# Transposing spread inverses and finishing tile 1 first, behind the attention of an eight-core kernel

## The chip, the cores and the metric

The kernel runs on the 8 cores of one Trainium2 chip, one of the eight sequences of the batch on each, with no traffic between them. A time is device microseconds (us) of the slowest core, from a run's start to its end. An engine's name in the profile is PE for TensorE's matmuls and PEld for its weight loads, DVE for VectorE, ACT for ScalarE, POOL for GpSimd, SP for SyncE, which issues all transfers.

## The reference

For each sequence (256 rows of 128 numbers, float32):

```python
x = x + xattn(layernorm(x), ctx, ctx, mask)    # 16 heads of 8 numbers, softmax over 256 keys
x = x + ffn(layernorm(x))                      # 4 experts of 2730, the best 2 mixed by softmax

# xattn
q, k, v = proj(query, wq, bq), proj(ctx, wk, bk), proj(ctx, wv, bv)
scores = where(mask == 0, -inf, q @ k.T / sqrt(8))
out = (softmax(scores) @ v) @ wo.T + bo

# ffn
weights = softmax of the two largest of x @ router_w, zero for the others
hidden = silu(x @ gate_w + gate_b) * (x @ up_w + up_b)
mixed = sum over experts of weights * (hidden @ down_w + down_b)
```

## The kernel before

Each core works through one sequence as two row tiles of 128 (tile 0 and tile 1, `qt` in the code). Attention runs over 8 units: unit u is four heads of one tile, units 0 to 3 of tile 0, units 4 to 7 of tile 1. Of each unit TensorE makes the scores (`score`, L775), VectorE the negated maximum of each row (L524), ScalarE the exponentials (L347); TensorE transposes the probabilities (`transpose_probs`, L787), VectorE and ScalarE copy one half each (`half0`, L535; `half1`, L359), and TensorE multiplies them with the values (`weigh_values`, L803), in four products of 32 columns side by side. All engines have a queue of their own and work in the order in which the program lists their instructions; semaphores with counts join them. The order in TensorE's list is written out by hand.

Behind the last exponential (unit 7's) there are two ways to the attention's output.

The first is for units 0 to 5 (all of tile 0, half the heads of tile 1). The values weighted by the probabilities, with the sum of the probabilities beside them, lie with heads along the partitions. VectorE copies them (`copy_ov`, L539, into `ov`), TensorE transposes them (`transpose_ov`, L819: four transpositions for tile 0, two for tile 1), VectorE divides by the sums (`divide`, L546 and L548, into `onat`), TensorE transposes again (`transpose_o`, L825), and a copy brings the outcome into `oT`: VectorE's for tile 0 (L587), ScalarE's for tile 1 (L390).

The second is for the last two units, 6 and 7 (`DIRECT = 2`). Their sums come from the exponentials themselves (`probsum`). VectorE inverts them (`invert_sums`, L559, into `rsum`: 4 numbers per row and unit), TensorE spreads each inverse over the 32 rows of its head by a product whose stationary operand repeats it (`spread_inverses`, L812: four products per unit, each of 32 columns), ScalarE copies the spread inverses (L387), and VectorE multiplies the weighted values by them (`divide_direct`, L555, into `odiv`).

Then TensorE adds up each tile in a PSUM bank: the residual (`add_residual`, L832), the product of `oT` with the output weights (`project_out`, L837; 128 rows deep for tile 0, 64 for tile 1), and for tile 1 two products of `odiv` (`project_direct`, L842). Tile 0 is finished first; the semaphore `s_wo` counts finished tiles. VectorE takes each tile's statistics for the second layer norm (L447, L451, L455) in the order 0, 1, GpSimd raises the variance to -1/2 (L254), VectorE normalises (L459), TensorE transposes (L846), ScalarE makes the rounded copy `xhi` (L367). In the meantime ScalarE loads the table of its next function (L391) and TensorE does eight products of a constant that nobody reads (`keep_warm`, L733).

The feed-forward part needs `xhi` of both tiles. It is 44 steps of weights, each with products for gate and up (L906, L907, L909) and, three steps later, down (L926, L927, L933), and keeps TensorE busy to the end.

Of the kernel before, what the change touches and what calls it, by code (L numbers as in the profile page):

```python
# [7 lines left out]
ACT = mybir.ActivationFunctionType  # L8
# [5 lines left out]
P = 128  # L14
B, S, D = 8, 256, 128
HEADS, DK = 16, 8
VW = 32
QT = S // P
G = 4
HG = HEADS // G  # L20
UNITS = QT * G
# [19 lines left out]
DIRECT = 2  # L41
# [7 lines left out]
def need(engine, sem, value):  # L49

    if value > 0:
        engine.wait_ge(sem, value)


def program(nc, x, ctxT, mask, wts, wo_heads, bv, bo, consts, wpair, wlast, biases, dbT, router, shares, out):
    ctx = ExitStack()
    with ctx:
        def sb(name, shape, dt=F32):
            return ctx.enter_context(nc.sbuf_tensor(name, shape, dt))

        def sem(name):
            return ctx.enter_context(nc.semaphore(name))
# [3 lines left out]
        ident = cst[:, C_ID:C_ID + P]  # L66
# [19 lines left out]
        qhead = sb("qhead", [P, G, HG, S], F32R)  # L86
        vaug = sb("vaug", [P, QT, HEADS, VW])
        probsum, rsum = sb("probsum", [P, DIRECT, HG]), sb("rsum", [P, DIRECT, HG])
        turn = sb("turn", [P, UNITS])
        negtop = [sb(f"negtop{r}", [P, HG]) for r in range(4)]  # L90
        prob = [sb(f"prob{r}", [P, HG, S]) for r in range(2)]
# [3 lines left out]
        onat, oT = sb("onat", [P, QT, P]), sb("oT", [P, S])  # L95
# [33 lines left out]
        inverse_bank, value_bank = bank[3], [bank[4], bank[0]]  # L129
        o_bank, oT_bank, wo_bank = ovb, ovb, [bank[2], bank[5]]  # L130
# [3 lines left out]
        def routing(at, *shape):  # L134
# [19 lines left out]
        s_proj, s_v, s_vaug = sem("qk_projected"), sem("v_projected"), sem("values_made")  # L154
        s_qkhi, s_pack = sem("qk_low_rows_rounded"), sem("qk_packed")
        s_late, s_late_lo, s_late_pack = sem("late_projected"), sem("late_low_rows_rounded"), sem("late_packed")
        s_warm = sem("warm_set")
        s_qhd, s_qhp = sem("qhead_made_vector"), sem("qhead_made_pool")
        s_mb, s_xb = sem("maskb_made"), sem("bias_added")
        s_sc, s_top, s_exp, s_pt = sem("scores_done"), sem("top_made"), sem("probs_made"), sem("probs_transposed")  # L160
# [1 line left out]
        s_ov, s_ovt, s_rden, s_onat = sem("ov_copied"), sem("ov_transposed"), sem("rden_made"), sem("onat_made")  # L162
        s_rsum, s_spread_r, s_inv, s_od = (sem("last_sums_inverted"), sem("inverses_spread"), sem("inverses_copied"),
                                           sem("last_units_divided"))
        s_ot, s_oT0, s_oT1 = sem("o_transposed"), sem("oT_copied_vector"), sem("oT_copied_scalar")
        s_wo, s_x1 = sem("wo_done"), sem("x1_made")
        s_stat2, s_var2, s_rstd2, s_xn2 = sem("stats2_made"), sem("variance2_made"), sem("rstd2_made"), sem("xn2_made")
        s_xt, s_x1t, s_xhi, s_xlo, s_acc0 = (sem("xn2_transposed"), sem("x1_transposed"), sem("xhi_made"), sem("xlo_made"),
# [21 lines left out]
        def packed(n, g):  # L190

            return PROJ.index((n, g)) + 1

        def width(n, g):

            return P if (n, g) == (0, 0) else S
# [46 lines left out]
        def _(pool):  # L243
# [26 lines left out]
            for g in range(1, G):  # L270
                pool.wait_ge(s_pack, packed(0, g))
                by_head(pool, g, 0, HG, 0).then_inc(s_qhp, 1)
                if g == 1:
                    key_bias(1)
# [37 lines left out]
        def _(act):  # L312
# [72 lines left out]
            half1(UNITS - 1)  # L385
            act.wait_ge(s_spread_r, DIRECT)
            act.activation(inverse[:, :, :], inverse_bank[:, 0:DIRECT * P], ACT.Copy).then_inc(s_inv, 1)  # L387
            act.wait_ge(s_ot, 2)
            rows = DK * HG * (G - DIRECT)
            act.activation(oT[0:rows, P:2 * P], oT_bank[1][0:rows, 0:P], ACT.Copy).then_inc(s_oT1, 1)  # L390
            act.activation(preload[:, 1:2], one[:, :], ACT.Silu)  # L391
            for qt in range(QT):
                high_part(qt)
# [51 lines left out]
        def _(dve):  # L445
# [94 lines left out]

            def divide(qt):

                dve.wait_ge(s_ovt, qt + 1)
                n = HEADS if qt == 0 else HG * (G - DIRECT)
                o = o_bank[qt][:, 0:n * VW].rearrange("p (h r) -> p h r", r=VW)
                dve.reciprocal(rden[:, qt, 0:n], o[:, :, DK]).then_inc(s_rden, 1)  # L546
                dve.wait_ge(s_rden, qt + 1)
                dve.tensor_tensor(onat[:, qt, 0:DK * n].rearrange("p (h d) -> p h d", d=DK), o[:, :, 0:DK],  # L548
                                  rden[:, qt, 0:n].unsqueeze(2).to_broadcast([P, n, DK]), ALU.mult).then_inc(s_onat, 1)

# [5 lines left out]

            def invert_sums(d):
                dve.wait_ge(s_exp, 2 * (UNITS - DIRECT + d + 1))
                dve.reciprocal(rsum[:, d, :], probsum[:, d, :]).then_inc(s_rsum, 1)  # L559

            def new_x(t):
                return wo_bank[t][:, 0:P]
# [18 lines left out]
            invert_sums(0)  # L581
            half0(UNITS - 1)
            invert_sums(1)
            for qt in range(QT):
                divide(qt)
            dve.wait_ge(s_ot, 1)
            dve.tensor_copy(oT[:, 0:P], oT_bank[0][:, 0:P]).then_inc(s_oT0, 1)  # L587
            for d in range(DIRECT):
                divide_direct(d)

# [129 lines left out]
        def _(pe):  # L720
# [29 lines left out]
            for kt in range(QT):  # L750
                ins = pe.matmul(v_bank[:, kt * P:(kt + 1) * P], ctx_sb[:, kt * P:(kt + 1) * P], w4[:, 2, :],
                                start=True, stop=True)
# [7 lines left out]
                      start=True, stop=True).then_inc(s_late, 1)  # L760
# [18 lines left out]
            def transpose_probs(u, half):  # L779
                pe.wait_ge(s_exp, 2 * u + half + 1)  # L780
                if u == 0:
                    pe.wait_ge(s_pack, packed(0, 2))
                if u < UNITS - 1:
                    need(pe, (s_pt0, s_pt1)[half], u)
                for j in range(2):
                    for kt in range(QT):
                        ins = pe.transpose(ptb[u][half][:, (2 * j + kt) * P:(2 * j + kt + 1) * P],  # L787
                                           prob[u % 2][:, 2 * half + j, kt * P:(kt + 1) * P], ident)
                ins.then_inc(s_pt, 1)

            def weigh_values(u):

                g, d = u % G, u - (UNITS - DIRECT)
                dst, at = (value_bank[d], 0) if d >= 0 else (ovb[u // G], g * P)
                pe.wait_ge(s_pt0, u + 1)
                pe.wait_ge(s_pt1, u + 1)
                if u == 0:
                    pe.wait_ge(s_pack, len(PROJ))
                    pe.wait_ge(s_late_pack, 1)
                    pe.wait_ge(s_vaug, 1)  # L800
                for kt in range(QT):
                    for j in range(HG):
                        ins = pe.matmul(dst[32 * j:32 * j + VW, at:at + P], vaug[:, kt, HG * g + j, :],  # L803
                                        probT[u % 2][:, j, kt, :], start=kt == 0, stop=kt == QT - 1)
                ins.then_inc(s_pv, 1)

            def spread_inverses(d):

                pe.wait_ge(s_rsum, d + 1)
                pe.wait_ge(s_exp, 2 * UNITS)  # L810
                for j in range(HG):
                    ins = pe.matmul(inverse_bank[32 * j:32 * j + VW, d * P:(d + 1) * P],  # L812
                                    rsum[:, d, j:j + 1].to_broadcast([P, VW]), ident, start=True, stop=True)
                ins.then_inc(s_spread_r, 1)

            def transpose_ov(qt):
                pe.wait_ge(s_ov, qt + 1)
                for g in range(G if qt == 0 else G - DIRECT):
                    ins = pe.transpose(o_bank[qt][:, g * P:(g + 1) * P], ov[:, qt, g, :], ident)  # L819
                ins.then_inc(s_ovt, 1)  # L820

            def transpose_o(qt):
                rows = P if qt == 0 else DK * HG * (G - DIRECT)
                pe.wait_ge(s_onat, qt + 1)
                pe.transpose(oT_bank[qt][0:rows, 0:P], onat[:, qt, 0:rows], ident).then_inc(s_ot, 1)  # L825

            def add_residual(qt):

                pe.wait_ge(s_xb, 1)
                if qt == 0:  # L830
                    pe.wait_ge(s_exp, 2 * UNITS - 1)
                pe.matmul(wo_bank[qt][:, 0:P], ident, xb[:, qt, :], start=True, stop=False)  # L832

            def project_out(qt):
                rows = P if qt == 0 else DK * HG * (G - DIRECT)
                pe.wait_ge((s_oT0, s_oT1)[qt], 1)
                return pe.matmul(wo_bank[qt][:, 0:P], oT[0:rows, qt * P:(qt + 1) * P], w4[0:rows, 3, :],  # L837
                                 start=False, stop=qt == 0)

            def project_direct(d):  # L840
                pe.wait_ge(s_od, d + 1)
                return pe.matmul(wo_bank[1][:, 0:P], odiv[:, d, :], wo_sb[:, d, :], start=False, stop=d == DIRECT - 1)  # L842
# [24 lines left out]
                transpose_probs(UNITS - 2, half)  # L867
            weigh_values(UNITS - 3)
            transpose_probs(UNITS - 1, 0)
            transpose_ov(0)  # L870
            transpose_probs(UNITS - 1, 1)
            transpose_ov(1)
            weigh_values(UNITS - 2)
            spread_inverses(0)
            spread_inverses(1)
            transpose_o(0)
            weigh_values(UNITS - 1)
            transpose_o(1)
            pe.wait_ge(s_wo_in, 32)
            add_residual(0)  # L880
            project_out(0).then_inc(s_wo, 1)
            add_residual(1)
            project_direct(0)
            project_out(1)
            project_direct(1).then_inc(s_wo, 1)
            keep_warm(TAIL_WARM, inverse_bank)
            for qt in range(QT):
# [165 lines left out]
```

## Time and profile before

| | |
|---|---|
| median of 3 runs | 135.89 us (135.36 to 136.22) |
| the profiled execution's own time | 136.31 us |
| its span on the slowest core (core 2) | 134.5 us |
| spans of the eight cores | 132.5 to 134.5 us |
| TensorE busy, matmuls | 126.8 us (94%) |
| ScalarE, VectorE, GpSimd busy | 115.5, 100.7, 99.6 us |

The span goes from the first to the last instruction on a core; the time also holds what lies around it, 1.8 us in this execution. Busy shares are means over stages of different kinds; the chain that ended last says which engine held up the end at each moment. A name such as L825 is a line of the kernel, and "128*32" is the part of TensorE's array that an instruction uses, rows by columns.

### The profile page before, as it was taken

The page shows a single profiled execution, that of the slowest core. Times are in us where ns is not written, and L with a number is a line of the kernel's source. Part 1 is how long each engine was busy: PE and PEld are TensorE (multiplying, and loading weights), DVE is VectorE, ACT ScalarE, POOL GpSimd, SP SyncE. Part 2 cuts the span into 40 slices and gives each one's busy share as a digit, 9 for nine tenths or more (in the row PEclk, how much of TensorE's full clock was granted, in tenths as well). Part 3 has the DMA queues.
Part 4 walks back from the last instruction along what each step waited for, and adds up shares of the span by engine and source line. Part 5 has one row for each costly group of instructions (what it writes and reads, how often), then busy time and mean ns, then how long its engine had stood idle before and what let it go on. Part 6 is the DMA issues. An engine that isn't in the chain of part 4 may idle for free.

```text
span 134.5 us, 3227 instructions; the slowest of 8 cores (132.5 to 134.5 us)
## 1 busy us (share of the span) xinstructions
PE 126.8 (94%) x1103; PEld 119.0 (89%) x1103; DVE 100.7 (75%) x286; ACT 115.5 (86%) x250; POOL 99.6 (74%) x74
## 2 busy tenths in 40 slices
PE   7995699999889999999999999999999999999990
PEld 5683588877679999999999999999999999999990
DVE  0696989996536898886867689779686876967682
ACT  4569689995559999999999999999999999999750
POOL 3444699993307999998998888999887899898200
PEclk9999779999999999999999999999999999999999
DMA  2618971344000777777459998666777666200001
GB/s 92 149 20 262 259 254 41 92 121 136 9 0 5 189 158 217 182 195 220 116 150 177 288 277 267 175 215 143 205 197 174 212 149 214 91 0 0 5 0 39
DMA packets 8800, 19.14 MB, mean 142 GB/s; under 512 B 1224, under 2 KB 3024, under 8 KB 8784
## 3 DMA queue, kind: packets, MB, share of 16 engines
q1 hardware_dynamic: 8784, 18.94, 51.1%
q8 instruction: 9, 0.15, 0.6%
q14 instruction: 7, 0.06, 0.2%
HBM read 18.80 MB, written 0.14 MB: 141 GB/s over the span
## 4 chain that ended last, share of the span: by engine, by line
PE 84%; DVE 5%; DMA 4%; SPq 2%; issue 2%; POOL 1%; ACT 0%
PE bank L906 15%; PE bank L909 15%; PE bank L907 15%; PE bank L933 8%; PE bank L926 7%; PE bank L927 7%; PE bank L787 5%; DMA bv_sb<-in_bv 4%; PE bank L803 3%; PE bank L775 3%; DVE bank L524 1%; DVE qkpack L469 1%; POOL qhead L201 1%; PE bank L937 0%; PE bank L842 0%
## 5 line engine op out<-in xcount | busy, mean ns | idle before, releaser
L289 POOL TENSOR_TENSOR wlo<-wraw,whi 128x768 fp32r<-128x768 f32 (+1 forms) x44 | 80.9, 1841 | 12.8 <-ACT whi L424 11.8
L673 DVE SCALAR_TENSOR_TENSOR bank<-bank,wbias,gact 128x256 f32<-128x256 f32 x84 | 37.3, 488 | 20.9 <-ACT gact L402 20.9
L906 PE MATMUL bank<-xhi,whi 128*128 128x256 f32 x172 | 48.7, 283 | 0.4 <-ACT xhi L367 0.4
L909 PE MATMUL bank<-xlo,whi 128*128 128x256 f32 x172 | 48.3, 281 | 0.0
L907 PE MATMUL bank<-xhi,wlo 128*128 128x256 f32 x172 | 48.2, 281 | 0.0
L402 ACT ACTIVATE gact<-bank,wbias 128x256 f32<-128x256 f32 x88 | 37.4, 483 | 3.8 <-PE bank L909 2.2
L424 ACT ACTIVATE whi<-wraw 128x768 fp32r<-128x768 f32 (+1 forms) x41 | 35.2, 858 | 0.1
L906 PEld LDWEIGHTS bank<-xhi,whi 128*128 128x128 f32 x172 | 32.3, 188 | 0.6 <-ACT xhi L367 0.6
L909 PEld LDWEIGHTS bank<-xlo,whi 128*128 128x128 f32 x172 | 32.6, 189 | 0.0
L907 PEld LDWEIGHTS bank<-xhi,wlo 128*128 128x128 f32 x172 | 32.3, 188 | 0.0
L690 DVE TENSOR_TENSOR hlo<-bank,hhi 128x512 fp32r<-128x512 f32 x40 | 27.3, 683 | 0.2
L418 ACT ACTIVATE hhi<-bank 128x512 fp32r<-128x512 f32 x40 | 24.5, 612 | 0.0
L926 PE MATMUL bank<-hhi,whi 128*128 128x256 f32 x84 | 22.0, 284 | 0.0
L927 PE MATMUL bank<-hhi,wlo 128*128 128x256 f32 x84 | 22.0, 282 | 0.0
L933 PE MATMUL bank<-hlo,whi 128*128 128x256 f32 x84 | 17.3, 283 | 0.0
L927 PEld LDWEIGHTS bank<-hhi,wlo 128*128 128x128 f32 x84 | 16.0, 190 | 0.0
L926 PEld LDWEIGHTS bank<-hhi,whi 128*128 128x128 f32 x84 | 15.8, 188 | 0.0
L347 ACT ACTIVATE prob<-bank,negtop 128x256 f32<-128x256 f32 x32 | 13.2, 481 | 0.7 <-DVE negtop L524 0.7
L524 DVE CUSTOM_DVE_ANT_0 bank<-bank,maskb 128x256 f32<-128x256 f32 x32 | 12.8, 449 | 0.6 <-PE bank L775 0.6
L933 PEld LDWEIGHTS bank<-hlo,whi 128*128 128x128 f32 x84 | 13.1, 189 | 0.0
L775 PE MATMUL bank<-qkpack,qhead 128*128 128x256 f32 x32 | 8.5, 355 | 2.6 <-DVE vaug L488 1.4
L201 POOL TENSOR_TENSOR qhead<-qkpack,cst 128x512 fp32r<-128x512 f32 x7 | 7.1, 1044 | 4.7 <-DVE qkpack L469 4.7
(123 smaller groups left out, 138.6 us busy)
## 6 DMA issues: line engine op xcount, KB each, us to landing
wraw<-in_wpair SPq DMA_DIRECT2D x40, 384.0 KB, 3.8
wraw<-in_wlast SPq DMA_DIRECT2D x4, 320.0 KB, 3.1
mixb<-shares SPq DMA_DIRECT2D x1, 512.0 KB, 7.2
mask_sb<-in_mask SPq DMA_DIRECT2D x2, 128.0 KB, 3.6
x<-in_x SPq DMA_DIRECT2D x1, 128.0 KB, 2.4
w<-in_wts SPq DMA_DIRECT2D x1, 128.0 KB, 2.3
ctx_sb<-in_ctxT SPq DMA_DIRECT2D x1, 128.0 KB, 3.2
w<-in_wts SPq DMA_DIRECT2D x2, 64.0 KB, 6.1
```

The lines of the kernel that those rows point to most:

```text
L289: pool.tensor_tensor(lo[:, 0:w], raw[:, 0:w], hi[:, 0:w].bitcast(F32), ALU.subtract).then_inc(s_w, 1)
L402: ins = act.activation(gact[m % 2][0:rows, c * S:(c + 1) * S], gate_bank[m % 2][0:rows, c * S:(c + 1) * S], ACT.Silu, bias=wbias[0:rows, e ...
L418: act.activation(hhi[m % HID_RING][:, :], up_bank[m % UP_RING][:, :], ACT.Copy).then_inc(s_hhi, 1)
L424: act.activation(whi[m % SPLIT_RING][:, 0:w], wraw[m % RAW_RING][:, 0:w], ACT.Copy).then_inc(s_wha, 1)
L673: ins = dve.scalar_tensor_tensor(out=dst, in0=src, scalar=bias, in1=gate, op0=ALU.add, op1=ALU.mult)
L690: dve.tensor_tensor(hlo[m % HID_RING][:, :], up_bank[m % UP_RING][:, :], hhi[m % HID_RING][:, :].bitcast(F32), ALU.subtract).then_inc(s_hl ...
L906: pe.matmul(dst, hi, xhi[:, :], start=True, stop=False)
L907: pe.matmul(dst, lo, xhi[:, :], start=False, stop=False)
L909: return pe.matmul(dst, hi, xlo[:, :], start=False, stop=True)
L926: pe.matmul(dst, hi[:, at[c]], high[c], start=(pair, c) == (0, 0), stop=False)
L927: pe.matmul(dst, lo[:, at[c]], high[c], start=False, stop=False)
L933: ins = pe.matmul(dst, hi[:, at[c]], low[c], start=False, stop=False)
```

## The change

Five things change, all behind the last exponential.

- The inverses of each of the last two units are spread by VectorE and one transposition: `invert_sums` gets a second instruction, a copy of the 4 inverses per row into `rspread`, each repeated 32 times, and TensorE transposes that 128x128 tile in one instruction, in place of four products.
- TensorE transposes tile 1's `ov` between the two halves of the last unit's probabilities and tile 0's behind them; before it was the other way round. VectorE's divisions change order too (`ending`: tile 1 counts first).
- Both tiles' `transpose_o` stand behind the last `weigh_values`, tile 1's first. Before, tile 0's stood ahead of it.
- ScalarE copies both tiles' `oT`, tile 1's first; VectorE's copy is gone.
- Of the output products, both residuals come first, then tile 1's projection, the first direct product, tile 0's projection (which finishes tile 0), and the second direct product (which finishes tile 1).

```diff
+        rspread = sb("rspread", [P, DIRECT, HG, VW])
...
+        def ending(qt):
+
+            return QT - qt
...
             act.wait_ge(s_spread_r, DIRECT)
             act.activation(inverse[:, :, :], inverse_bank[:, 0:DIRECT * P], ACT.Copy).then_inc(s_inv, 1)
-            act.wait_ge(s_ot, 2)
+            act.wait_ge(s_ot, ending(1))
             rows = DK * HG * (G - DIRECT)
             act.activation(oT[0:rows, P:2 * P], oT_bank[1][0:rows, 0:P], ACT.Copy).then_inc(s_oT1, 1)
+            act.wait_ge(s_ot, ending(0))
+            act.activation(oT[:, 0:P], oT_bank[0][:, 0:P], ACT.Copy).then_inc(s_oT0, 1)
...
             def divide(qt):
 
-                dve.wait_ge(s_ovt, qt + 1)
+                dve.wait_ge(s_ovt, ending(qt))
...
             def invert_sums(d):
                 dve.wait_ge(s_exp, 2 * (UNITS - DIRECT + d + 1))
-                dve.reciprocal(rsum[:, d, :], probsum[:, d, :]).then_inc(s_rsum, 1)
+                dve.reciprocal(rsum[:, d, :], probsum[:, d, :]).then_inc(s_rsum1, 1)
+                dve.wait_ge(s_rsum1, d + 1)
+                dve.tensor_copy(rspread[:, d, :, :], rsum[:, d, :].unsqueeze(2).to_broadcast([P, HG, VW])).then_inc(s_rsum, 1)
...
-            for qt in range(QT):
+            for qt in reversed(range(QT)):
                 divide(qt)
-            dve.wait_ge(s_ot, 1)
-            dve.tensor_copy(oT[:, 0:P], oT_bank[0][:, 0:P]).then_inc(s_oT0, 1)
...
-                for j in range(HG):
-                    ins = pe.matmul(inverse_bank[32 * j:32 * j + VW, d * P:(d + 1) * P],
-                                    rsum[:, d, j:j + 1].to_broadcast([P, VW]), ident, start=True, stop=True)
-                ins.then_inc(s_spread_r, 1)
+                pe.transpose(inverse_bank[:, d * P:(d + 1) * P], rspread[:, d, :, :].rearrange("p h v -> p (h v)"),
+                             ident).then_inc(s_spread_r, 1)
...
             transpose_probs(UNITS - 1, 0)
+            transpose_ov(1)
+            transpose_probs(UNITS - 1, 1)
             transpose_ov(0)
-            transpose_probs(UNITS - 1, 1)
-            transpose_ov(1)
             weigh_values(UNITS - 2)
             spread_inverses(0)
             spread_inverses(1)
-            transpose_o(0)
             weigh_values(UNITS - 1)
             transpose_o(1)
+            transpose_o(0)
             pe.wait_ge(s_wo_in, 32)
             add_residual(0)
+            add_residual(1)
+            project_out(1)
+            project_direct(0)
             project_out(0).then_inc(s_wo, 1)
-            add_residual(1)
-            project_direct(0)
-            project_out(1)
             project_direct(1).then_inc(s_wo, 1)
```

## Rows read from the trace of the kernel before

**Rows 1.** The page, chain that ended last: shares of the span by engine.

```profile
PE 84%; DVE 5%; DMA 4%; SPq 2%; issue 2%; POOL 1%; ACT 0%
```

**Rows 2.** Cores: span, mean granted TensorE clock (1.000 is full).

```profile
core 0: 132.5 us, clock 1.000
core 2: 134.5 us, clock 0.987
```

**Rows 3.** Core 0's chain in order of time: start, us, what.

```profile
35.94 0.39 PE bank L906
```

**Rows 4.** Core 2's chain in order of time: start, us, what.

```profile
30.50 0.44 PE bank L819 x4
...
31.59 0.57 PE bank L803 x16
32.16 0.44 PE bank L812 x16
32.60 0.26 PE bank L825
...
33.43 0.23 PE bank L825
33.66 0.22 PE bank L832 x2
...
34.56 0.41 PE bank L837 x2
34.97 0.43 PE bank L842 x2
35.43 0.31 DVE stat L447
...
36.21 0.56 POOL rstd L254
...
37.96 0.38 PE bank L906
```

**Rows 5.** Core 2's timeline, VectorE and ScalarE: start, us, engine, line, operation.

```profile
29.98 0.42 DVE L539 COPY ov<-bank 128x256 f32<-128x256 f32 x1
...
30.53 0.69 DVE L535 COPY probT<-bank 128x512 f32<-128x512 f32 x1
...
31.14 0.17 DVE L559 RECIPROCAL rsum<-probsum 128x4 f32<-128x4 f32 x1
...
31.93 0.22 DVE L548 TENSOR_TENSOR onat<-bank,rden 128x64 f32<-128x64 f32 x1
...
32.90 0.29 DVE L587 COPY oT<-bank 128x128 f32<-128x128 f32 x1 [0.74 <-PE bank L825]
...
33.70 0.27 ACT L390 ACTIVATE oT<-bank 64x128 f32<-64x128 f32 x1 [0.65 <-PE bank L825]
...
34.15 0.30 DVE L447 BATCH_NORM_STATS2 stat<-bank 128x6 f32<-128x128 f32 x1 [0.28 <-PE bank L837]
...
35.98 0.15 DVE L455 TENSOR_SCALAR mv<-mv 128x1 f32<-128x1 f32 x1
```

**Rows 6.** Core 2's timeline, TensorE (PEld: weight loads).

```profile
30.23 0.47 PEld L819 LDWEIGHTS bank<-cst,ov 128*128 128x128 f32 x4
...
30.66 0.47 PEld L787 LDWEIGHTS bank<-cst,prob 128*128 128x128 f32 x4
...
32.53 0.14 PEld L825 LDWEIGHTS bank<-cst,onat 128*128 128x128 f32 x1 [0.20 <-issue]
...
35.23 1.05 PE L733 MATMUL bank<-warm 128*128 128x256 bf16 x8
```

**Rows 7.** Core 2's stretches: busy time of each engine (instructions), granted clock, DMA.

```profile
11.00:15.00 4.00, 1.48 (x11) 1.01 (x10) 2.98 (x13) 3.21 (x9) 1.67 (x2) 1.00 0.92 264
15.00:19.00 4.00, 3.89 (x22) 3.48 (x20) 3.81 (x19) 3.21 (x8) 3.41 (x4) 0.57 0.90 286
36.30:38.00 1.70, 0.70 (x3) 0.32 (x3) 0.88 (x4) 0.82 (x4) 0.46 (x1) 1.00 0.00 0
```

More of the change, by code:

```diff
@@ L156, in program @@
         s_late, s_late_lo, s_late_pack = sem("late_projected"), sem("late_low_rows_rounded"), sem("late_packed")
-        s_warm = sem("warm_set")
+        s_warm, s_rsum1 = sem("warm_set"), sem("last_sums_one_each")
         s_qhd, s_qhp = sem("qhead_made_vector"), sem("qhead_made_pool")
@@ L164, in program @@
                                            sem("last_units_divided"))
-        s_ot, s_oT0, s_oT1 = sem("o_transposed"), sem("oT_copied_vector"), sem("oT_copied_scalar")
+        s_ot, s_oT0, s_oT1 = sem("o_transposed"), sem("oT_copied_tile0"), sem("oT_copied_tile1")
         s_wo, s_x1 = sem("wo_done"), sem("x1_made")
@@ L546, in divide @@
                 dve.reciprocal(rden[:, qt, 0:n], o[:, :, DK]).then_inc(s_rden, 1)
-                dve.wait_ge(s_rden, qt + 1)
+                dve.wait_ge(s_rden, ending(qt))
                 dve.tensor_tensor(onat[:, qt, 0:DK * n].rearrange("p (h d) -> p h d", d=DK), o[:, :, 0:DK],
@@ L823, in transpose_o @@
                 rows = P if qt == 0 else DK * HG * (G - DIRECT)
-                pe.wait_ge(s_onat, qt + 1)
+                pe.wait_ge(s_onat, ending(qt))
                 pe.transpose(oT_bank[qt][0:rows, 0:P], onat[:, qt, 0:rows], ident).then_inc(s_ot, 1)
```

## The prediction

> **What bounds the kernel now.** I read the chain that ended last first: TensorE holds 84% of it and no transfer holds a tenth [rows 1]. So a microsecond counts only where it delays TensorE or stands in one of TensorE's few gaps. Then I compared cores. The spans of core 2 and core 0 differ by 134.5 - 132.5 = 2.0 us [rows 2]; the first feed-forward product (L906) starts at 35.94 on core 0 [rows 3] and at 37.96 on core 2 [rows 4], 2.02 apart. What delays the feed-forward start therefore reaches the end whole, and the question is: when does it start with the changed tail?
>
> The chain in order of time, behind the last exponential, is the third view. In [rows 4] TensorE works without a break through the transpositions of `ov` (L819), two `weigh_values` (L803), the spread (L812), two `transpose_o` (L825) and the output products (L832, L837, L842) to 34.97 + 0.43 = 35.40. Here the chain leaves TensorE for the first time: tile 1's statistics on VectorE from 35.43, GpSimd's power from 36.21, normalisation, transposition, copy, and the first product at 37.96. Tile 0's statistics began at 34.15 [rows 5], beside TensorE's last products; they cost nothing. That cover is what I follow.
>
> **The change part by part.** Sums are made in core 2's profiled execution: 136.31 us in all, span 134.5. That is 0.42 above the median of 135.89, so the difference found is added to the median.
>
> *TensorE's own work from 31.37 to the last product.* Before, in chain terms [rows 4]: two `ov` transpositions 0.22 (half of four at 0.44), L803 0.57, L812 0.44, L825 0.26, L803 0.57, L825 0.23, one 0.22 for each of L832, L837, L832, L842 (one row stands for the four), then L837 0.41 and L842 0.43: 4.01 us.
>
> After: four `ov` transpositions now stand behind the last probabilities, 0.44; L803 0.57; two spreading transpositions; L803 0.57; tile 1's `transpose_o` 0.23; tile 0's 0.11 (a quarter of 0.44); two residuals 0.44; tile 1's projection 0.41 and the product behind it 0.43 (the 64-row operand still stands between two full ones); tile 0's projection 0.22; the last product 0.22. The spread's new form has no row. From below it is two transpositions at 0.11, 0.22. From above, each pays what `transpose_o` paid behind the 32-column L812, 0.26, so 0.52. I take 0.26 + 0.11 = 0.37, as only the first follows a 32-column product; L825's weight load stood 0.20 waiting for nothing visible in just that place [rows 6]. Sum: 4.01 again. The spread saves 0.07, and the transposition of tile 0's outputs, no longer paying for the change of shape, is 0.15 cheaper; four `ov` transpositions for two cost 0.22 more.
>
> The rule that speaks against the spread's new form is in the Trainium skill, "TensorEngine Tiling (Array Packing)", under Key Properties: going to another tiling mode drains TensorE. By it the spread leaves the mode that it shared with the product ahead of it; two bare transpositions would make the sum 3.86, and with one drain ahead of them it is the 4.01 worked out above. The trace agrees, by the 0.20 of that weight load.
>
> *The wait put in front.* Tile 1's `ov` is now transposed first, and its copy on VectorE ends at 29.98 + 0.42 = 30.40 [rows 5], while before tile 0's loads began at 30.23 [rows 6]. Behind that wait stand the last unit's transpositions, which began to load at 30.66 [rows 6]. If the two transpositions start at 30.45 and take 0.25 to load, these start at 30.70: 0.04 late. Ends: 0, if ScalarE and not TensorE's order had set 30.66, and 0.22, the whole shift from 30.23 to 30.45. I take 0.04, the difference of those loads.
>
> *The two copies on VectorE* (`rspread`, 128 elements per row). The nearest row is the 128x128 copy L587, 0.29; the ends are a 4-element operation, 0.17, and a 256-element copy, 0.42 [rows 5]. The first stands ahead of `half0(7)`: behind the `ov` copy's end at 30.40, a reciprocal and the copy, this begins at about 30.80 instead of 30.53 and ends 0.69 later, at 31.49. Then the second reciprocal and copy end near 31.9. TensorE reaches the spread at 31.37 + 0.04 + 0.44 + 0.57 = 32.42 [rows 4], so about 0.5 us of cover is left; at 0.42 a copy 0.25 is left. Without cover, each 0.1 delays the last `weigh_values`, queued behind the spread, by 0.1. The divisions ended 0.84 behind the second reciprocal (31.93 + 0.22 against 31.14 + 0.17) [rows 5]; 0.84 behind 31.9 is 32.7, and `transpose_o` comes only after the last `weigh_values`, at about 33.4. Cost: nothing.
>
> *Both copies of `oT` on ScalarE.* A copy is 0.27 [rows 5]. Tile 1's starts at about 33.7 as now; tile 0's ends near 34.2, and its projection, second from last, starts behind 34.9. The table load that follows is moved back by a quarter microsecond and has until the first transposition of `xn2`, near 37. VectorE loses its 0.29 copy ahead of the two direct divisions, but their inverses come from ScalarE no sooner. Nothing gained, nothing lost.
>
> *Tile 0 finished last but one.* This is the price. Its projection ended at 33.66 + 0.22 + 0.22 = 34.11 [rows 4]; VectorE took it up at 34.15. Now it ends one product ahead of the end, 0.22 before 35.40 + 0.04, at 35.22, and its statistics start at 35.26. VectorE does tile 0's three operations, then tile 1's. One tile takes from 35.43 [rows 4] to 35.98 + 0.15 = 36.13 [rows 5], 0.70 us, or 0.62 when the next operation is let in ahead of the end. Tile 1's begin at 35.92 instead of 35.43, +0.49 (+0.41 with 0.62). I take +0.45. The rest of the path is the same length: GpSimd's first power (0.56) ends about where the second begins, and the first normalisation fits in the second power's shadow, as both are still in order.
>
> So the feed-forward part starts 0.45 us later, at about 38.4, and the kernel takes 135.89 + 0.45 = 136.3 us. Bounds by the unknowns: -0.15 (spread at 0.22) and +0.15 (at 0.52), the wait -0.04 to +0.18, the statistics -0.04 to +0.04, so +0.2 to +0.8.
>
> **The rivals.**
>
> *Not slower.* TensorE pays for a change of shape only where it also stops for a semaphore that arrived late, and the new order, whose operands are all early, pays for none. Place: the spread 0.22 instead of 0.37, tile 1's projection and the product behind it 0.22 each instead of 0.41 and 0.43; 0.55 in all. It decides once more than 0.45 is saved: 135.89 + 0.45 - 0.55 = 135.8. For it: every change of shape in this stretch also begins with a wait. Against it: tile 1's `oT` was ready at 33.70 + 0.27 = 33.97 [rows 5] and its projection still took 0.41 at 34.56.
>
> *The change doesn't do what it says: the spread gets no shorter, and TensorE waits for the copies.* A copy priced as the 512-element one (0.69) would put `half0(7)` at 31.2 to 31.9 and the second copy's end at 32.8, 0.4 behind TensorE's arrival; with the statistics that is 136.7. Against: the 128-element operations here take 0.3.
>
> *The granted clock falls in the longer gap.* Core 2 shows the price: after a stretch of 4 us with 1.48 us of TensorE work, the clock was 0.57 in the next 4 us [rows 7], partly at the 1.2 GHz level, which costs 4 x (1 - 0.57) = 1.7 us where TensorE is the bound. Behind the output products TensorE now has the warming products from 35.23 for 1.05 [rows 6], then 0.70 busy in 1.70 us at a clock of 1.00 [rows 7]; 0.45 us of idleness would be added. That would be 138.0. Against: the emptier stretch was twice as long and followed no such dense work.
>
> **How the numbers follow.** Forecast (later by 0.2 to 0.8): 0.72, at 136.3. Not slower: 0.10, 135.8. Waiting for the copies: 0.10, 136.7. Clock: 0.08, 138.0. The runs shown go from 135.36 to 136.22, about half a microsecond to either side, so the forecast case reaches from 135.7 to 136.9; this takes in the second and most of the third case, and with a tenth added the range is 135.7 to 137.0. A change under 1%, 1.36 us, can't be told from none. Within 1%: the first three cases but for their edges, 0.89. Slower: the clock case and a little of the third, 0.09. Faster by over 1%: no case gives it, 0.02.
>
> **What would show it.** In the changed profile: tile 0's first statistics row 0.2 us ahead of TensorE's last output product, not 1.2, and tile 1's directly behind tile 0's in VectorE's order; the stretch from the last `weigh_values` to the last product of about the same length; the spread two instructions, with a gap of about 0.2 ahead of the first; ScalarE's tile 0 copy ended well before its projection; the first feed-forward product 8.4 us behind the start of tile 1's `ov` copy, not 37.96 - 29.98 = 7.98. Were TensorE's last product to end 0.4 us earlier against the start of the stretch, the forecast would be wrong in its first step; were tile 1's statistics not behind tile 0's, in its last.

## The result, and the profile after

The changed kernel takes 137.33 us (median of 4 runs, 137.22 to 137.61) against 135.62 us for the kernel before (4 runs, 135.08 to 136.22). It is 1.7 us slower, 1.0126 by these medians. The ratio on record, 1.0161 with a 95% interval of 1.0118 to 1.0203, counts fast runs alone; most runs of the experiments below, those of the kernel before too, were in a slow state in which the cores of one die show a lower clock. The forecast was 136.3 us, 0.45 slower, with a range of 135.7 to 137.0; the time lies outside it.

Lines of the changed kernel are some numbers further down: L559 is L566, the new copy is L568, L535 is L542, L539 is L546, the spread is L818, the output products are L842 and L847, L447 is L454, L906 is L911.

The page of the changed kernel, its head and the chain that ended last, by engine:

```profile
span 135.8 us, 3201 instructions; the slowest of 8 cores (133.5 to 135.8 us)
...
PE 72%; DVE 14%; DMA 5%; issue 3%; SPq 2%; POOL 1%; ACT 0%
```

TensorE held 84% of the chain [rows 1]; 12 points of that have left it, and VectorE has 9 of them. That says where to look: something on VectorE now ends last in the attention. It is not a price. Behind such an end the chain is followed back along VectorE's own instructions, here as far as 10.31 us, and most of the 9 points are the score maxima on the way (L531, 6% and 2% of the span). The chain in order of time names the moment (core 4, the slowest; start, us, what):

```profile
28.91 1.70 issue
30.61 0.68 DVE probT L542
```

"issue" is time in which the engine waited for nothing that the profile shows: 1.70 us, from just behind the start of the first new copy to `half0(7)`. The timeline of the same core shows what lies there (start, us, engine, line, operation):

```profile
28.33 0.42 DVE L546 COPY ov<-bank 128x256 f32<-128x256 f32 x1
...
28.79 1.82 POOL L294 TENSOR_TENSOR wlo<-wraw,whi 128x768 fp32r<-128x768 f32 x1
...
28.88 1.81 DVE L568 COPY rspread<-rsum 128x128 f32<-128x128 f32 x1
...
30.61 0.68 DVE L542 COPY probT<-bank 128x512 f32<-128x512 f32 x1
...
31.41 0.23 DVE L568 COPY rspread<-rsum 128x128 f32<-128x128 f32 x1
...
31.69 0.14 PEld L818 LDWEIGHTS bank<-cst,rspread 128*128 128x128 f32 x1 [0.81 <-DVE rspread L568]
...
34.28 0.39 PE L847 MATMUL bank<-wo_sb,odiv 128*128 128x128 f32 x2
...
34.48 0.30 DVE L454 BATCH_NORM_STATS2 stat<-bank 128x6 f32<-128x128 f32 x1 [1.45 <-PE bank L842]
...
35.10 0.29 DVE L454 BATCH_NORM_STATS2 stat<-bank 128x6 f32<-128x128 f32 x1
...
37.62 0.39 PE L911 MATMUL bank<-xhi,whi 128*128 128x256 f32 x1 [0.37 <-ACT xhi L372]
```

Two things are to be seen. The first `rspread` copy takes 1.81 us and the second, of the same size, 0.23. The first runs beside GpSimd's subtraction of the third step's weights, which ends at 28.79 + 1.82 = 30.61, and at that moment VectorE goes on; at the second GpSimd is idle. And tile 1's statistics (35.10) now stand behind tile 0's (34.48), where tile 0's had been hidden [rows 5].

I measure this stretch from the start of tile 1's `ov` copy to the first feed-forward product. It is 7.98 us on every core of the kernel before (37.96 - 29.98 on core 2 [rows 4, 5]) and 9.26 to 9.29 on every core of the changed one. Two parts of it are used below: to the end of the last output product, 5.41 before and 6.32 after; from there to the first feed-forward product, 2.57 before and 2.95 after.

A third thing stands behind that. Spans and granted clocks of the changed kernel's cores differ:

```profile
core 4: 135.8 us, clock 0.987
...
core 7: 134.4 us, clock 1.000
```

Core 7 begins the feed-forward part later than core 4 (37.81 against 37.62) and ends earlier. Their stretches, core 4's two first and then core 7's two (busy time of each engine, granted clock third from the end):

```profile
34.70:37.60 2.90, 1.51 (x10) 0.79 (x8) 2.06 (x10) 0.87 (x5) 1.12 (x2) 1.00 0.00 0
38.00:41.70 3.70, 3.70 (x21) 3.70 (x19) 1.04 (x3) 1.84 (x4) 0.08 (x1) 0.54 0.00 0
...
34.90:37.80 2.90, 1.50 (x10) 0.77 (x8) 2.06 (x10) 0.87 (x5) 1.12 (x2) 1.00 0.00 0
38.00:42.00 4.00, 4.00 (x34) 3.97 (x34) 1.62 (x7) 3.02 (x8) 1.17 (x1) 1.00 0.00 0
```

On core 4 the clock fell to the lower level, 1.2 GHz, for most of 3.7 us. The same fall stands on cores 1 and 6. From the first feed-forward product to the end core 4 takes 135.8 - 37.62 = 98.18 us, core 7 134.4 - 37.81 = 96.59: the fall costs 1.59 us. It didn't come on every core, though the work in the gap ahead of it was the same (1.51 us on core 4, 1.50 on core 7).

### The profile page after: what moved, and what is told of

It is laid out like the page before. It is cut to its first block, busy times and chain, and to the rows that moved or that the text cites. A ratio compares the mean times of both kernels' runs of the same rounds, so it can differ in the third digit from the quotient of the medians.

```text
span 135.8 us, 3201 instructions; the slowest of 8 cores (133.5 to 135.8 us)
## 1 busy us (share of the span) xinstructions
PE 126.6 (93%) x1089; PEld 118.9 (88%) x1089; DVE 101.8 (75%) x287; ACT 115.2 (85%) x251; POOL 99.6 (73%) x74
## 4 chain that ended last, share of the span: by engine, by line
PE 72%; DVE 14%; DMA 5%; issue 3%; SPq 2%; POOL 1%; ACT 0%
PE bank L911 16%; PE bank L914 15%; PE bank L912 15%; PE bank L938 7%; PE bank L931 7%; PE bank L932 7%; DVE bank L531 6%; DMA bv_sb<-in_bv 5%; DVE probT L542 3%; DVE negtop L531 2%; DVE qkpack L476 1%; POOL rstd L259 1%; DVE ov L546 1%; PE bank L942 0%; PE bank L842 0%
## 5 line engine op out<-in xcount | busy, mean ns | idle before, releaser
L911 PE MATMUL bank<-xhi,whi 128*128 128x256 f32 x172 | 49.5, 288 | 0.4 <-ACT xhi L372 0.4
L914 PE MATMUL bank<-xlo,whi 128*128 128x256 f32 x172 | 49.0, 285 | 0.0
L912 PE MATMUL bank<-xhi,wlo 128*128 128x256 f32 x172 | 48.9, 285 | 0.0
L911 PEld LDWEIGHTS bank<-xhi,whi 128*128 128x128 f32 x172 | 33.1, 192 | 0.6 <-ACT xhi L372 0.6
L914 PEld LDWEIGHTS bank<-xlo,whi 128*128 128x128 f32 x172 | 33.3, 193 | 0.0
L912 PEld LDWEIGHTS bank<-xhi,wlo 128*128 128x128 f32 x172 | 33.0, 192 | 0.0
L531 DVE CUSTOM_DVE_ANT_0 bank<-bank,maskb 128x256 f32<-128x256 f32 x32 | 12.7, 449 | 0.0
L794 PE MATMUL bank<-cst,prob 128*128 128x128 f32 x64 | 9.5, 274 | 0.0
```

The lines of the kernel that those rows point to most:

```text
L911: pe.matmul(dst, hi, xhi[:, :], start=True, stop=False)
L912: pe.matmul(dst, lo, xhi[:, :], start=False, stop=False)
L914: return pe.matmul(dst, hi, xlo[:, :], start=False, stop=True)
```

## The experiments

The theories are named in what was expected. The runs stand on three chips, four, four and three kernels on each with the kernel before beside them. On these chips the granted clock in the feed-forward part was 0.81 to 0.91 and the kernel before took 143 to 145 us too: a time is compared with the kernel before on its own chip, while the stretch up to the first feed-forward product repeats to 0.05 us on all of them. Intervals of the experiments' ratios come from resampling the runs.

**1. The copies read from PSUM.**

```diff
-                dve.reciprocal(rsum[:, d, :], probsum[:, d, :]).then_inc(s_rsum1, 1)
+                dve.wait_ge(s_exp, 2 * UNITS - 1)
+                rs = bank[2][:, 2 * P + HG * d:2 * P + HG * (d + 1)]
+                dve.reciprocal(rs, probsum[:, d, :]).then_inc(s_rsum1, 1)
                 dve.wait_ge(s_rsum1, d + 1)
-                dve.tensor_copy(rspread[:, d, :, :], rsum[:, d, :].unsqueeze(2)...
+                dve.tensor_copy(rspread[:, d, :, :], rs.unsqueeze(2)...
```

> The changed kernel, but the reciprocals are written to PSUM and the two spreading copies read them from there; size, place and order stay. Theory P: the first copy took 1.80 us because a float32 copy on VectorE from SBUF to SBUF is held while a GpSimd operation on SBUF runs; from PSUM it isn't held. Then both copies take about 0.3 us, VectorE copies the last unit's first half without a gap, and the first feed-forward product starts 8.4 us behind the start of tile 1's ov copy (before 7.98, changed kernel 9.29), so that the time is 1.000 to 1.008 of before. Rival F: the first such copy is slow by itself (its first use, the repeated read of four numbers), whatever GpSimd does: 1.8 us again, 9.3 us, 1.016.

Core 0's timeline:

```profile
27.91 0.42 DVE L546 COPY ov<-bank 128x256 f32<-128x256 f32 x1
...
28.36 1.82 POOL L294 TENSOR_TENSOR wlo<-wraw,whi 128x768 fp32r<-128x768 f32 x1
28.46 0.29 DVE L570 COPY rspread<-bank 128x128 f32<-128x128 f32 x1
...
36.24 0.39 PE L913 MATMUL bank<-xhi,whi 128*128 128x256 f32 x1 [0.37 <-ACT xhi L372]
```

The reciprocals go to PSUM too, behind a wait for the bank to be free; the first copy still starts 0.55 us behind the `ov` copy, as in the changed kernel. GpSimd's subtraction starts 0.1 us ahead of it as there, and the copy takes 0.29. The stretch is 8.33 us, 0.94 less than in the changed kernel. That is theory P's. The time isn't: 145.72 against 143.93 us, 1.0125 (1.009 to 1.015). On two of eight cores the clock fell at the start of the feed-forward part (0.50 and 0.55 from 37 to 39 us), so the held copy isn't the whole loss.

**2. GpSimd later.**

```diff
                 pool.wait_ge(s_whp, m + 1)
+                if m == AHEAD - 1:
+                    pool.wait_ge(s_rsum, DIRECT)
                 low(m)
```

> The changed kernel, but GpSimd's third subtraction (the low part of the third step's weights) waits for both spreading copies, so GpSimd is idle beside them; VectorE and TensorE are as in the changed kernel. Theory P: the first copy takes 0.23 to 0.3 us, the first feed-forward product starts 8.4 us behind tile 1's ov copy, 1.000 to 1.008 of before; the third subtraction ends two to three microseconds later, still well ahead of the step that needs it. Rival F: the first copy takes 1.8 us as in the changed kernel, 9.3 us, 1.016.

Core 0's timeline:

```profile
28.94 0.42 DVE L548 COPY ov<-bank 128x256 f32<-128x256 f32 x1
...
29.49 0.23 DVE L570 COPY rspread<-rsum 128x128 f32<-128x128 f32 x1
...
30.80 1.82 POOL L294 TENSOR_TENSOR wlo<-wraw,whi 128x768 fp32r<-128x768 f32 x1 [1.50 <-DVE rspread L570]
...
37.27 0.39 PE L913 MATMUL bank<-xhi,whi 128*128 128x256 f32 x1 [0.37 <-ACT xhi L374]
```

The very copy that took 1.81 takes 0.23 with GpSimd idle; it isn't slow by itself, and rival F falls. The stretch is 8.33 again. The time, 145.79 us or 1.013 (1.010 to 1.016), misses the expectation as in the first run; the clock fell on five of eight cores.

**3. The kernel before with the copies, unused.**

```diff
...
                 dve.reciprocal(rsum[:, d, :], probsum[:, d, :]).then_inc(s_rsum, 1)
+                dve.wait_ge(s_rsum, d + 1)
+                dve.tensor_copy(rspread[:, d, :, :], rsum[:, d, :].unsqueeze(2)...).then_inc(s_rsum1, 1)
```

> The kernel before, with the two spreading copies added behind its reciprocals; nothing reads them, and the inverses are spread by products as before. Theory P: the first copy waits 1.4 to 1.8 us for GpSimd and everything behind it on VectorE is late: the second reciprocal, which the spread waits for, and tile 0's division, which the last weigh_values stands behind; the first feed-forward product comes 9.2 to 9.4 us behind tile 1's ov copy, the time is 1.007 to 1.016 of before. Rival: what TensorE does in the changed kernel (its new order and the new spread) made the loss, and not the copies on VectorE: then this is as before, 8.0 us and 1.000 to 1.003.

Core 0's timeline:

```profile
27.89 0.42 DVE L540 COPY ov<-bank 128x256 f32<-128x256 f32 x1
...
28.43 1.81 DVE L562 COPY rspread<-rsum 128x128 f32<-128x128 f32 x1
...
37.16 0.38 PE L909 MATMUL bank<-xhi,whi 128*128 128x256 f32 x1 [0.37 <-ACT xhi L368]
```

The stretch is 9.27 us, and the time 145.29 against 143.93, 1.009 (1.007 to 1.014). The copies alone make TensorE late: the last output product ends at 6.70, not 5.41. The last step, from there to the first feed-forward product, is 2.57 as before, and no core's clock fell there. That the stretch is as long as in the changed kernel is chance. Here all 1.29 us come from the copies, as tile 0's `transpose_o` stands ahead of the last `weigh_values` and waits for a division behind them; in the changed kernel the copies cost 0.94, and the last step has the other 0.35 to 0.38.

**4. More warming products.**

```diff
-FRONT_WARM, GAP_WARM, EARLY_WARM, TAIL_WARM = 20, 1, 2, 8
+FRONT_WARM, GAP_WARM, EARLY_WARM, TAIL_WARM = 20, 1, 2, 14
```

> The changed kernel with 14 warming products instead of 8 behind the last output product. Theory W: on some cores the granted clock fell to the lower level at the start of the feed-forward part because TensorE had too little to do in the gap behind the warming products; with the gap filled, it stays at 1.00 on all cores from 36 to 44 us, the slowest core loses about 1.6 us, and the time is 1.004 to 1.010 of before instead of 1.016. Rival X: the fall goes back to the earlier gaps ahead of the spread, which stay; then some cores still show about 0.55 for 3 to 4 us, and the time is 1.016 of before.

Core 0's stretches, behind the last output product and from the first feed-forward product:

```profile
35.40:38.20 2.80, 2.17 (x16) 1.37 (x13) 2.04 (x9) 0.77 (x5) 1.12 (x2) 1.00 0.00 0
38.30:42.00 3.70, 3.70 (x30) 3.67 (x31) 1.39 (x5) 2.66 (x8) 0.70 (x1) 1.00 0.00 0
```

With six products more in the gap, the clock is 1.00 there on all eight cores. The earlier gap ahead of the spread is still there, so rival X falls. The time is 145.45 us, 1.011 (1.007 to 1.016), just above the expected 1.004 to 1.010: 1.52 us more than before, the late start's 1.29 and 0.23 besides. The interval leaves room for more, so it is the granted clock and not this time that decides.

**5. Tile 0 finished earlier.** The first experiment's kernel and

```diff
             add_residual(1)
-            project_out(1)
-            project_direct(0)
             project_out(0).then_inc(s_wo, 1)
+            project_direct(0)
+            project_out(1)
             project_direct(1).then_inc(s_wo, 1)
```

> The changed kernel with both copies read from PSUM (as in the first experiment) and one move in TensorE's order: both residuals, then tile 0's projection, which finishes tile 0, then the direct product, tile 1's projection, the second direct product. The theory that tile 0's statistics cost what the first experiment still loses (8.33 against 7.98 us from tile 1's ov copy to the first feed-forward product): the last output product stays at 5.38, the step from there to the first feed-forward product goes back from 2.95 to 2.57, so 7.95 in all; the granted clock stays at 1.00 on all cores from 34 to 44 us, and the time is 0.997 to 1.003 of before. Rival: the 0.35 us lies in TensorE's products or in the copies on ScalarE: then 8.2 to 8.4 us.

The last step is back at 2.57 us and no clock fell, as expected. But the last output product ended at 5.60, not 5.38, so the stretch is 8.17 and not 7.95. Core 0's timeline has the reason:

```profile
31.98 0.30 PEld L844 LDWEIGHTS bank<-w,oT 128*128 128x128 f32 x2 [0.15 <-ACT oT L397]
```

ScalarE still copies tile 1's `oT` first, and tile 0's projection, moved forward, waits for its own copy: it holds 0.45 us of the chain, where that of the first experiment holds 0.24. So the longer last step was tile 0's statistics, and the move paid 0.22 for a wait on ScalarE, a place that the rival had named. Time: 144.88 against 144.97 us, 0.999 (0.997 to 1.005), no difference.

**6. Tile 1 at full width.** From the kernel before; the main lines:

```diff
+            pool.memset(onat[:, 1, DK * HG * (G - DIRECT):P], 0.0).then_inc(s_pset, 1)
...
-            transpose_o(0)
             weigh_values(UNITS - 1)
+            transpose_o(0)
             transpose_o(1)
             add_residual(0)
-            project_out(0).then_inc(s_wo, 1)
             add_residual(1)
+            project_out(0).then_inc(s_wo, 1)
             project_direct(0)
             project_out(1)
             project_direct(1).then_inc(s_wo, 1)
```

> The kernel before, with its spread by products and no copies on VectorE, and three things: both transpositions of the divided outputs stand behind the last weigh_values and ScalarE copies both (as in the change, tile 0 first); the second half of tile 1's divided outputs is set to zero early, so that its transposition and its projection use all 128 rows and TensorE's array keeps one shape from there to the end; both residuals, then tile 0's projection, the direct product, tile 1's projection, the second direct product. By the chain of before: tile 1's two ov transpositions 0.22, 0.57, spread 0.44, 0.57, transpositions 0.26 and 0.11, residuals 0.44, four products of 0.22 instead of 0.22, 0.22, 0.41 and 0.43: 3.49 instead of 4.01 us, so the first feed-forward product 7.4 to 7.6 us behind tile 1's ov copy and 0.995 to 0.998 of before. Rival: the slow 0.41 and 0.43 come from waiting for operands and not from the change of the array's shape; then they stay and the gain is 0.15 us or less, 7.8 to 8.0 us.

Core 0's timeline, TensorE:

```profile
31.95 0.46 PE L837 MATMUL bank<-w,oT 128*128 128x128 f32 x2
...
32.25 0.39 PE L842 MATMUL bank<-wo_sb,odiv 128*128 128x128 f32 x2
...
32.48 0.39 PE L837 MATMUL bank<-w,oT 128*128 128x128 f32 x2
...
32.70 0.39 PE L842 MATMUL bank<-wo_sb,odiv 128*128 128x128 f32 x2
```

Products follow each other at 0.22 to 0.30 us, and tile 1's projection (32.48) has lost its gap: in [rows 4] it and the product behind it held 0.41 and 0.43. The stretch is 7.41 us, 0.57 less than before. The order of the products changed along with the width, and no run parts the two. The time is 144.16 against 144.97 us, 0.994 (0.991 to 0.997).

**7 and 8. The copies from PSUM with 14 and with 8 warming products, side by side.** The first experiment's edit, with and without the fourth's.

> The changed kernel with both copies read from PSUM and 14 warming products instead of 8. If the copy held by GpSimd and the fall of the clock in the longer gap are all that the prediction missed, this is what was forecast: the first feed-forward product 8.3 us behind tile 1's ov copy, the granted clock 1.00 on all cores from 34 to 44 us, 1.001 to 1.005 of before. Rival: something else in the change costs time in the feed-forward part: then more than 1.007.

> The kernel of the first experiment once more (both copies read from PSUM, 8 warming products), beside the one with 14. By the theory of the gap, the granted clock falls to about half at the start of the feed-forward part on some cores of nearly every execution, at a price of up to 1.6 us on such a core: 1.005 to 1.013 of before, 0.5 to 1.5 us above the kernel with 14. Rival: the falls seen so far were chance and not the longer gap's: then as the kernel with 14, 1.001 to 1.005.

Both have a stretch of 8.33 us. Core 6's stretches, with 8 warming products:

```profile
33.50:36.40 2.90, 1.82 (x13) 1.07 (x11) 2.28 (x9) 0.86 (x5) 1.12 (x2) 1.00 0.00 1
37.00:40.50 3.50, 3.50 (x19) 3.47 (x19) 1.12 (x4) 1.81 (x4) 0.00 (x0) 0.56 0.00 0
```

and with 14:

```profile
33.50:36.40 2.90, 2.17 (x15) 1.39 (x13) 2.10 (x10) 0.89 (x4) 1.12 (x2) 1.00 0.00 0
37.00:40.50 3.50, 3.50 (x32) 3.50 (x31) 1.43 (x4) 3.15 (x9) 1.30 (x1) 1.00 0.00 0
```

The first stretch of each is not cut at the same place of the program; core 6's own gap, from its last output product to its first feed-forward product, holds 1.55 us of TensorE's work with 8 products and 2.21 with 14. In the 3.5 us of the second stretch TensorE does 19 products with 8 and 32 with 14. With 8, three of eight cores fell; the time is 146.49 against 144.97 us, 1.011 (1.007 to 1.014). With 14, none fell, and it is 144.93, 1.000 (0.997 to 1.002). By these medians the six products are worth 1.56 us.

**9 to 11. Three kernels on another chip.** The changed kernel, the seventh's and the sixth's, without an edit.

> The changed kernel itself, beside the two below on one chip. By both theories (the copy held by GpSimd, the clock falling in the longer gap): 9.27 us from tile 1's ov copy to the first feed-forward product, a fall of the granted clock to about half on some cores there, 1.009 to 1.020 of before.

> The changed kernel with the copies read from PSUM and 14 warming products, once more, for its time on another chip: 8.33 us, no fall, 1.000 to 1.005 of before; so 0.009 or more of the changed kernel's loss is the held copy and the clock. Rival: above 1.007, a loss of another kind.

> The kernel with tile 1's outputs at full width and the spread by products, once more, for its time on another chip: 7.41 us from tile 1's ov copy to the first feed-forward product against 7.98, so 0.57 us or 0.996 of before, between 0.992 and 0.999. Rival: the gain of 0.8 us seen so far was partly the clock's: 0.998 to 1.002.

Before: 143.41 us. The changed kernel: 145.81, 1.017 (1.012 to 1.021), stretch 9.28. Its profiled execution has no fall on any core, against the expectation, and took 145.14, under the median. With the copies from PSUM and 14 warming products: 143.89, 1.003 (1.002 to 1.007), stretch 8.34. Tile 1 at full width: 143.24, 0.999 (0.997 to 1.004), stretch 7.41; the 0.57 us doesn't show in this median, whose runs spread over 1.9 us. It lies in the expectation's range and in the rival's, so the gain is shown in the stretch, and in the time on one chip of two.

Counted over all profiled executions: where TensorE's gap had 2.95 us and 8 warming products, the clock fell on 13 of 40 cores (3, 2, 5, 3 and 0 of 8); where it had 2.57 us, or 14 products, on none of 64.

## Why the prediction was wrong

*What bounds the kernel, and the passing on to the end: right.* From the first feed-forward product to the end a core with the clock at 1.00 takes 96.59 us after (core 7) and 134.5 - 37.96 = 96.54 before.

*TensorE's own work: right.* The sum of 4.01 with 0.04 for the wait put the last output product at 35.44 - 29.98 = 5.46; without the held copy it is 5.38. The spread, the term without a row, holds 0.37 of the chain in the first experiment, as reckoned. The wait in front cost nothing: the last unit's transpositions began to load 0.65 behind the start of the `ov` copy, against 30.66 - 29.98 = 0.68 in [rows 5, 6].

*"The two copies on VectorE ... Cost: nothing": this step failed,* and with it 0.94 us. I bounded the copy by 0.17 and 0.42 from rows of VectorE [rows 5], all of which read PSUM or are 4 elements wide, and never looked at what GpSimd did at that moment, though its subtraction stands in the same timeline of core 2:

```profile
29.50 1.82 POOL L289 TENSOR_TENSOR wlo<-wraw,whi 128x768 fp32r<-128x768 f32 x1
```

It goes on to 31.32, over the place behind 30.40 where the first copy was to stand; on core 0, where the clock had not fallen in the attention, it starts 0.44 us behind the `ov` copy (28.40 against 27.96). In place of 0.29 the first copy took 1.81, as long as GpSimd held on; the cover of 0.5 that I had reckoned was not enough. `half0(7)`, the second reciprocal and the second copy stood behind it, then the second spread on TensorE, idle for 0.81 by its weight load, and the last `weigh_values`. The second rival has TensorE waiting for the copies, but for a slow copy of 0.69, not for one held for 1.81, and so a price of 0.4. Experiments 1 to 3 show the hold: another source, or an idle GpSimd, takes it away, and the copies by themselves make it.

The Trainium skill has the rule, in "SBUF — State Buffer" under "Who interferes with whom": VectorE and GpSimd share a pair of SBUF ports; a float32 copy from SBUF to SBUF on VectorE can run in a mode that needs it, and then whichever of the two starts first keeps it for its whole instruction. The trace agrees: GpSimd started 0.09 us ahead of the copy and VectorE went on at its end, 30.61. An operand in PSUM excludes that mode, by the Trainium skill, "VectorE: DVE Perf Modes", under "Mode 2×_2P". The trace agrees: from PSUM the copy took 0.29 beside the same subtraction.

*Tile 0 finished last but one: right, a little too dear.* As forecast, its first statistics start 0.19 us ahead of the end of TensorE's last product (34.48 against 34.28 + 0.39), and tile 1's stand behind them. Forecast 0.45; the last step grew from 2.57 to 2.95, 0.38, and the stretch without the held copy by 8.33 - 7.98 = 0.35.

*The granted clock: the third rival, at a chance of 0.08, came in as well.* Its price was put at 1.7 and is 1.59 on a core. What spoke against it, that the emptier stretch of the attention was longer and that dense work stood ahead, didn't hold: on 3 of 8 cores the clock fell behind a stretch of 2.90 us with 1.51 us of work. Over eight cores the slowest one decides. Were each core to fall by itself at the 13 in 40 counted above, an execution without a fall would come about 4 times in a hundred, by estimate; of the five counted, one had none. That is the second error: the chance leaves out that there are eight cores.

*The sum.* 1.71 us were lost. The later start is 9.27 - 7.98 = 1.29 of it, 0.94 for the copy and 0.35 for tile 0's statistics. The remaining 0.42 I put down to the clock; it is less than 1.59 since the slowest core before (core 2) had a fall of its own in the attention [rows 7], and cores start the feed-forward part up to a microsecond apart. In three of the changed kernel's four runs the slowest core is one below full clock, 0.9 to 1.4 us above the slowest one at full clock; in the fourth it is a core at full clock. So that split of 0.42 is argued. That the two causes together are the loss, as far as the intervals tell, is shown by the kernel without them, at 1.000 (0.997 to 1.002) and 1.003 (1.002 to 1.007) of before, where the forecast for it was 1.003. The later start by itself would put the time at 135.62 + 1.29 = 136.9 us, or 137.2 from the 135.89 of the forecast: about the range's upper edge of 137.0, before any fall of the clock. The range let only one rival come true at a time, and the held copy and the gap's fall come from different edits.

## What to carry to other kernels

Before a copy from SBUF to SBUF is put on VectorE, look at what GpSimd does at that moment: its price was the rest of GpSimd's instruction here, and what stands behind it on VectorE pays too; reading from PSUM avoided it. Work that was hidden beside TensorE's last products lengthens TensorE's gap when it comes out, and here the granted clock then fell on one core in three, so that a third of a microsecond turned into one and a half; six products more in the gap cost nothing. For a kernel timed by the slowest of eight cores, weigh a chance event by the chance that any core has it.

## What the runs showed of the hardware

- A 128x128 float32 copy on VectorE from SBUF to SBUF took 1.79 to 1.82 us, on every core of four kernels, where a GpSimd subtraction of 1.81 to 1.83 us had started about 0.1 us ahead of it, and 0.23 us with GpSimd idle; from PSUM it took 0.29 us beside the same subtraction.
- Behind the same gap, with the same work in it, the granted clock fell to 0.54 and 0.56 in the stretches shown (the 1.2 GHz level for most of them) on some cores of an execution and stayed at 1.00 on the others.
- A 64-row product between 128-row ones cost TensorE 0.41 and 0.43 us for itself and the next [rows 4]; padded with zeros to 128 rows, and in another order, it and its neighbours take 0.22 to 0.30.
